# Product order, placement of ternary units, buffers and input layouts in an eight-core attention and FFN kernel

### What does this kernel compute?

```python
xn = layernorm(x)                        # x: (2, 8192, 2048) f32
s = attention(xn, w_qkv, w_proj)         # w: ternary per group of 128, causal, 16 heads, 4 KV heads, rope
gate = silu((xn @ w_gate) * s_gate)      # int8 weights, 2048 x 8192
up = (xn @ w_up) * s_up
ffn = ((gate * up) @ w_down) * s_down    # 8192 x 2048
out = x + s * silu(ffn)
# ternary weight, group of 128:
scale = clip(mean(abs(wg)), 1e-8); w_ternary = clip(round(wg / scale), -1, 1) * scale
```

### What was edited?

The fifth and sixth products of a group change places: c takes its second product (M5) after a wait for S, then b its own (M2) after the wait for U. VectorE and ScalarE read the banks in that new order. A group's ternary units, formerly in a row after Y, stand one after Y, one after the reads of c, the rest at the group's end. U and Y become single buffers; the space holds two more buffers for x's quarters, whose loads are issued three ahead instead of one. The inputs xt, wt, w_gate, w_up and w_down come from the host in the order in which tiles are loaded, so that each partition's part of a load is one stretch. The copies into scr_wtb use two semaphores instead of four, and WK and WV share one.

```diff
-    w_gate = din("w_gate", [D, INTER], I8)
-    w_up = din("w_up", [D, INTER], I8)
-    w_down = din("w_down", [INTER, D], I8)
+    w_gate = din("w_gate", [32, 128, 16, 256], I8)
+    w_up = din("w_up", [32, 128, 16, 256], I8)
+    w_down = din("w_down", [32, 2, 128, 4, 512], I8)
...
-        XH = [at(f"XH{i}", 203776 + 2048 * i, [128, 512], F32) for i in range(2)]
+        XH = [at(f"XH{i}", (203776, 205824, 180224, 182272)[i], [128, 512], F32) for i in range(4)]
...
         def x_piece(i):
             b, k = i // 4, i % 4
-            src = xt[512 * k:512 * (k + 1), 512 * b:512 * (b + 1)] if b < 16 else \
-                xt_own[512 * k:512 * (k + 1), 512 * (b - 16):512 * (b - 15)]
-            return src.rearrange("(k p) t -> p k t", p=128)
+            return xt[b, k]
...
-                    e.dma_start(W[l % 3][:], w.rearrange("(k p) c -> p k c", p=128)[:, :, 256 * pair:256 * (pair + 1)]
-                                ).then_inc(f_wl[l % 3], 16)
+                    e.dma_start(W[l % 3][:], w[pair]).then_inc(f_wl[l % 3], 16)
...
# VectorE, one group
-                for u in ELEMS[n]:
+                for u in ELEMS[n][0:1]:
                     dve_elem(v, u)
...
+                v.tensor_tensor(U[:], U[:], c, ALU.subtract).then_inc(f_v, 1)
+                if mat == 1:
+                    v.wait_ge(f_sil, q + 1)
+                    v.scalar_tensor_tensor(H12[:], c, suc[:, t2:t2 + 1], g[:, 1], ALU.mult, ALU.mult)
+                for u in ELEMS[n][1:2]:
+                    dve_elem(v, u)
+                v.wait_ge(f_m, 7 * n + 6)
+                v.tensor_tensor(Y[:], Y[:], b, ALU.subtract).then_inc(f_w, 1)
...
+                for u in ELEMS[n][2:]:
+                    dve_elem(v, u)
                 if n < 4:
...
# ScalarE, x's quarters
-            if u + 1 < NX:
-                act_qload(s, u + 1)
-            s.wait_ge(x_l[u % 2], 16 * (u // 2 + 1))
+            if u + 3 < NX:
+                act_qload(s, u + 3)
+            s.wait_ge(x_l[u % 4], 16 * (u // 4 + 1))
...
# ScalarE, a gate group
+                    s.wait_ge(f_v, n + 1)
+                    s.activation(g[:, 1], c, AF.Silu, scale=sgc[:, t2:t2 + 1])
+                    for u in QTRS[n][1:]:
+                        act_quarter(s, u)
                     s.wait_ge(f_w, n + 1)
-                    s.activation(g[:, 2], b, AF.Silu, scale=sgc[:, t1:t1 + 1])
+                    s.activation(g[:, 2], b, AF.Silu, scale=sgc[:, t1:t1 + 1]).then_inc(f_silp, 1)
...
# TensorE, one group
+                if n == 0:
+                    t.wait_ge(n_cb, 12)
+                t.wait_ge(f_s3, n + 1)
+                for k in range(8):
+                    op = t.matmul(c, w[:, 8 + k, 128:256], xa[:, 6, k, :], start=False, stop=(k == 7),
+                                  skip_group_check=True)
+                op.then_inc(f_m, 1)
                 t.wait_ge(f_u, n + 1)
                 for k in range(8):
                     op = t.matmul(b, w[:, k, 0:128], xa[:, 5, k, :], start=False, stop=(k == 7),
-                                  skip_group_check=True)
-                op.then_inc(f_m, 1)
-                if n == 0:
-                    t.wait_ge(n_cb, 12)
-                for k in range(8):
-                    op = t.matmul(c, w[:, 8 + k, 128:256], xa[:, 6, k, :], start=False, stop=(k == 7),
                                   skip_group_check=True)
```

More of the change, by code:

```diff
@@ L135, in build_program @@
     xb = din("xb", [S, D], F32)
[L136 to L139, removed]
+    xt = din("xt", [20, 4, 128, 4, 512], F32)
+    wt = din("wt", [10, D, 512], F32)
     x_own = din("x_own", [NOWN, D], F32)
@@ L202, in build_program @@
         S3 = at("S3", 174080, [128, 512], F32)
-        U = [at(f"U{i}", 176128 + 2048 * i, [128, 512], F32) for i in range(2)]
-        Y = [at(f"Y{i}", 180224 + 2048 * i, [128, 512], F32) for i in range(2)]
+        U = at("U", 176128, [128, 512], F32)
+        Y = at("Y", 178176, [128, 512], F32)
         HR = [at(f"HR{i}", 184320 + 2048 * i, [128, 2, 512], BF16) for i in range(2)]
@@ L311, in build_program @@
         f_rp = [sem(f"f_rp{i}") for i in range(4)]
-        f_wp = [sem(f"f_wp{i}") for i in range(4)]
+        f_wp = [sem(f"f_wp{i}") for i in range(2)]
         f_rw = [sem(f"f_rw{i}") for i in range(2)]
@@ L323, in build_program @@
         f_hx = sem("f_hx")
-        x_l = [sem(f"x_l{i}") for i in range(2)]
+        x_l = [sem(f"x_l{i}") for i in range(4)]
         x_c = sem("x_c")
@@ L331, in build_program @@
         k_w = sem("k_w")
-        k_wv = sem("k_wv")
         k_wq = sem("k_wq")
@@ L447, in sp_ffn @@
                     e.dma_start(WK[:], scr_wt[:, :, 2048:2560]).then_inc(k_w, 16)
-                    e.dma_start(WV[:], scr_wt[:, :, 2560:3072]).then_inc(k_wv, 16)
+                    e.dma_start(WV[:], scr_wt[:, :, 2560:3072]).then_inc(k_w, 16)
                     e.wait_ge(x_mt, 1)
@@ L477, in sp_elem @@
             if k < 2:
-                e.wait_ge(f_wp[c % 4], 16 * (c // 4 + 1))
+                e.wait_ge(f_wp[c % 2], 16 * (c // 2 + 1))
                 e.wait_ge(f_ss, 128 * (2 * c + 2))
@@ L664, in pool_ffn @@
                     c = l // 5
[L665 to L668, removed]
+                    if c >= 2:
+                        e.wait_ge(f_wp[c % 2], 16 * (c // 2))
+                    e.dma_start(scr_wtb[c], wt[c]).then_inc(f_wp[c % 2], 16)
         def pool_kvq(e):
@@ L681, in pool_kvq @@
                         e.wait_ge(d_s[j % 3], 16 * (j // 3))
[L682 to L686, removed]
+                    e.dma_start(WD[j % 3][:, 0:4, :], w_down[pair, dq]).then_inc(d_l[j % 3], 16)
                 if j >= 1:
@@ L689, in pool_kvq @@
                     wd = WD[i % 3]
-                    e.wait_ge(d_l[i % 3], 32 * (i // 3 + 1))
+                    e.wait_ge(d_l[i % 3], 16 * (i // 3 + 1))
                     e.tensor_tensor(wd[:, 4], wd[:, 0], wd[:, 3], ALU.add)
@@ L875, in dve_ffn @@
                 v.wait_ge(f_s3, n + 1)
-                v.tensor_tensor(U[st][:], S3[:], b, ALU.add).then_inc(f_u, 1)
+                v.tensor_tensor(U[:], S3[:], b, ALU.add).then_inc(f_u, 1)
                 v.wait_ge(f_m, 7 * n + 3)
                 v.wait_ge(f_u, n + 1)
-                v.tensor_tensor(Y[st][:], U[st][:], a, ALU.add).then_inc(f_y, 1)
+                v.tensor_tensor(Y[:], U[:], a, ALU.add).then_inc(f_y, 1)
                 if n < 4:
@@ L897, in dve_ffn @@
                     dve_sub(v, n - (NG - 4))
+                g = G[q % 2]
+                hb, hx = HR[q % 2], HX
                 v.wait_ge(f_m, 7 * n + 5)
                 v.wait_ge(f_y, n + 1)
-                v.tensor_tensor(Y[st][:], Y[st][:], b, ALU.subtract).then_inc(f_w, 1)
+                v.tensor_tensor(U[:], U[:], c, ALU.subtract).then_inc(f_v, 1)
[6 more added lines that the diff above has]
+                v.tensor_tensor(Y[:], Y[:], b, ALU.subtract).then_inc(f_w, 1)
+                if mat == 1:
+                    v.scalar_tensor_tensor(H21[:], b, suc[:, t1:t1 + 1], g[:, 2], ALU.mult, ALU.mult)
                 v.wait_ge(f_w, n + 1)
-                v.tensor_tensor(d, Y[st][:], d, ALU.add).then_inc(f_c22, 1)
+                v.tensor_tensor(d, Y[:], d, ALU.add).then_inc(f_c22, 1)
                 if mat == 1:
-                    g = G[q % 2]
-                    hb, hx = HR[q % 2], HX
-                    v.wait_ge(f_sil, q + 1)
                     if q >= 2:
                         v.wait_ge(f_hst[q % 2], 16 * (q // 2))
-                    v.scalar_tensor_tensor(H21[:], b, suc[:, t1:t1 + 1], g[:, 2], ALU.mult, ALU.mult)
                     v.wait_ge(f_c22, n + 1)
                     v.scalar_tensor_tensor(hb[:, 1], d, suc[:, t2:t2 + 1], g[:, 3], ALU.mult, ALU.mult)
[L912 to L915, removed]
                 v.wait_ge(f_m, 7 * n + 7)
                 v.wait_ge(f_v, n + 1)
-                v.tensor_tensor(a, U[st][:], a, ALU.add).then_inc(f_c11, 1)
+                v.tensor_tensor(a, U[:], a, ALU.add).then_inc(f_c11, 1)
                 if mat == 1:
@@ L1109, in act_quarter @@
             t = u // 4
-            x = XH[u % 2]
+            x = XH[u % 4]
             if u >= 1:
                 s.wait_ge(x_s, u)
-            if u + 1 < NX:
-                act_qload(s, u + 1)
-            s.wait_ge(x_l[u % 2], 16 * (u // 2 + 1))
+            if u + 3 < NX:
+                act_qload(s, u + 3)
+            s.wait_ge(x_l[u % 4], 16 * (u // 4 + 1))
             if u % 4 == 0:
@@ L1125, in act_qload @@
             t, c = u // 4, u % 4
-            s.dma_start(XH[u % 2][:], xb[128 * t:128 * (t + 1), 512 * c:512 * (c + 1)]).then_inc(x_l[u % 2], 16)
+            s.dma_start(XH[u % 4][:], xb[128 * t:128 * (t + 1), 512 * c:512 * (c + 1)]).then_inc(x_l[u % 4], 16)
         def act_ffn(s):
@@ L1136, in act_ffn @@
             act_turned(s, 7)
-            act_qload(s, 0)
+            for u in range(3):
+                act_qload(s, u)
             for n in range(NG):
@@ L1412, in pe_kvq @@
```

(21 more changed lines are left out.)

### What did one profiled run look like?

One profiled execution on the slowest core, in us unless ns is written; L12 is line 12 of the kernel. 1 busy time (PEld: TensorE's weight loads), 2 busy tenths in 40 slices (PEclk: granted clock), 3 DMA queues, 4 the chain that ended last, 5 costly groups with the idle time before them and its releaser, 6 DMA issues.

```text
span 5238.8 us, 73809 instructions; the slowest of 8 cores (5181.5 to 5238.8 us)
## 1 busy us (share of the span) xinstructions
PE 4418.5 (84%) x20352; PEld 1981.2 (38%) x20352; DVE 3500.6 (67%) x4815; ACT 2400.1 (46%) x4543; POOL 1705.6 (33%) x1499
## 2 busy tenths in 40 slices
PE   4766767877787789878798898999999999999989
PEld 2322323333333334333343343444444444444444
DVE  5544545656566666654455886788888778888855
ACT  4322233333333342112233356776777777677732
POOL 4423223333233343456666831102100210210032
PEclk9888888888898999989899999999999999999999
DMA  7878786767676765569999943324333423443286
GB/s 178 148 154 142 166 165 147 153 159 161 147 167 151 158 157 137 127 150 296 293 298 297 279 152 125 121 103 145 129 121 125 143 105 120 162 145 134 91 266 213
DMA packets 572765, 868.67 MB, mean 166 GB/s; under 512 B 41680, under 2 KB 424656, under 8 KB 543952
## 3 DMA queue, kind: packets, MB, share of 16 engines
q1 hardware_dynamic: 306960, 555.61, 34.2%
q0 software_dynamic: 228544, 241.21, 23.1%
q10 hardware_dynamic: 36864, 67.13, 5.1%
HBM read 646.53 MB, written 247.67 MB: 171 GB/s over the span
## 4 chain that ended last, share of the span: by engine, by line
PE 45%; DVE 16%; DMA 16%; issue 7%; SPq 7%; ACT 4%; POOL 2%; DVEq 2%; ACTq 1%; another core or an unknown queue 1%; POOLq 0%
PE ps L1456 11%; PE ps L1478 6%; PE ps L1517 6%; DMA SBB<-scr_s 6%; DMA MB<-scr_mn 5%; PE ps L1562 4%; PE ps L1396 4%; PE ps L1402 2%; SPq L524 2%; PE ps L1366 2%; PE ps L1369 2%; PE ps L1387 2%; PE ps L1407 2%; PE ps L1436 2%; DVE DN L1032 2%
## 5 line engine op out<-in xcount | busy, mean ns | idle before, releaser
L1285 ACT ACTIVATE P<-ps,nshift 128x1024 bf16<-128x1024 f32 x960 | 1061.0, 1112 | 401.0 <-PE ps L1517 356.4
L1018 DVE TENSOR_TENSOR DN<-DN,P 128x1024 f32<-128x1024 f32 x840 | 1028.8, 1225 | 200.1 <-ACT P L1285 162.7
L1456 PE MATMUL ps<-BC,HC 128*128 128x512 bf16 x3584 | 950.2, 380 | 18.6 <-DMA HC<-scr_h 18.6
L1396 PE MATMUL ps<-A,W 128*128 128x512 bf16 x1024 | 323.4, 473 | 479.4 <-DVE U L876 479.4
L735 POOL TENSOR_TENSOR P<-P,mask 128x128 bf16<-128x128 bf16 x256 | 140.2, 568 | 1536.9 <-ACT P L1289 1404.8
L1517 PE MATMUL ps<-QB,KT 128*128 128x512 bf16 x1920 | 572.9, 380 | 9.6 <-DMA QB<-scr_q 6.4
L1478 PE MATMUL ps<-P,VT 128*128 128x512 bf16 x1920 | 571.5, 379 | 2.0 <-DVE YO L1004 1.9
L1456 PEld LDWEIGHTS ps<-BC,HC 128*128 128x128 bf16 x3584 | 348.2, 98 | 428.3 <-issue 26.2
L1170 ACT ACTIVATE G<-ps,sgc 128x512 f32<-128x512 f32 x64 | 44.0, 687 | 895.8 <-DVE Y L900 895.7
L1396 PEld LDWEIGHTS ps<-A,W 128*128 128x128 bf16 x1024 | 111.3, 113 | 661.6 <-issue 590.7
L651 POOL TENSOR_TENSOR WX<-W 128x1024 bf16<-128x1024 bf16 x70 | 148.2, 2117 | 605.1 <-DVE HX L930 399.6
(11 more groups left out here) (200 smaller groups left out, 7643.8 us busy)
## 6 DMA issues: line engine op xcount, KB each, us to landing
BC<-scr_wd SPq DMA_DIRECT2D x112, 1024.0 KB, 6.4
XH<-xb ACTq DMA_DIRECT2D x256, 256.0 KB, 4.4
PX<-xt SPq DMA_DIRECT2D x64, 1024.0 KB, 19.1
scr_wd<-WD POOLq DMA_DIRECT2D x64, 896.0 KB, 12.0
HC<-scr_h SPq DMA_DIRECT2D x56, 1024.0 KB, 12.8
scr_h<-HX SPq DMA_DIRECT2D x64, 640.0 KB, 5.1
W<-w_gate POOLq DMA_DIRECT2D x35, 1024.0 KB, 9.6
W<-w_up POOLq DMA_DIRECT2D x35, 1024.0 KB, 7.9
```

Of the source, the lines that this page charges most:

```text
L1018: v.tensor_tensor(dn[:], dn[:], P[j % 6][:], ALU.add).then_inc(v_acc, 1)
L1285: s.activation(P[j % 6][:], wide, AF.Exp, bias=bias).then_inc(a_exp, 1)
L1396: op = t.matmul(b, w[:, k, 0:128], xa[:, 5, k, :], start=False, stop=(k == 7), skip_group_check=True)
L1456: op = t.matmul(bank(6 + gi % 2), HC[ch % 5][:, k % 8, 128 * ts:128 * (ts + 1)], BC[cw % 5][:, k % 8, :], start=(k == 0), stop=(k == 31))
```

### What were the times without the change?

| | |
|---|---|
| Time, median of 3 runs | 5538.36 us (5244.69 to 5628.81) |
| Profiled execution, its own time | 5240.5 us |
| Its span, slowest core | 5238.8 us (cores from 5181.5) |
| Busy: TensorE, VectorE, ScalarE, GpSimd | 84%, 67%, 46%, 33% |
| Granted TensorE clock, mean | 0.931 to 0.935 over the cores |
| DMA | 868.67 MB in 572765 packets, 424656 of them listed under 2 KB |

### Did it help?

Run time went down by 4.0%.

The changed kernel took 5139.36 us in the median of 4 runs (5004.1 to 5502.09), the kernel before 5391.52 us in 4 (5231.17 to 5628.81). These medians hold executions in which the cores of one die ran at a lower granted clock; without those the ratio is 0.9599, interval 0.9501 to 0.9698. So the kernel became about 4% faster, where 4,850 us, a gain of 7.4% over the profiled run, was forecast. The profiled execution after took 5041.8 us, its slowest core a span of 5040.2 us.

A forecast was written before the change was run, and what follows sets the result against it. TensorE's waits for a late U and slow matmuls put about 600 us at stake in the first stage; 390 gained there and 25 in the second take 5,240 to about 4,830 us. Predicted 4,850 us, range 4,690 to 5,130.

The forecast's parts named there:

- The forecast mechanism: First stage: VectorE waits 311.2 us for SBB, three units in a row with loads two ahead, so U is late.
- I take both DMA waits as nearly gone: First stage: VectorE's 311.2 us for SBB and ScalarE's 193.6 + 107.0 us for x's quarters nearly vanish.
- VectorE's own work: First stage, up groups with three units: 16.6 us against TensorE's 12 plus 1.7 slack; about 220 us stays.
- slow matmuls: First stage: matmuls behind TensorE's stops take 473 and 411 ns instead of 380, over 1,024 each, another 127 us.
- the 390 forecast for it: First stage: of about 600 us at stake about 220 stays, so 390 us are gained.
- The second stage was to give 25 us: Second stage: DMA engines full, TensorE at 83%; longer packets may give 25 us.
- The way to the slower side: First stage: M5 needs ScalarE's copy one product earlier; 64 x 1.9 = 121 us lost, 5,360 us; chance of slower 0.02.

### Why was the prediction right in direction and wrong in size?

**The main cause of the gain, about 4% (ratio to the kernel before 0.9599, 0.9501 to 0.9698, where 4,850 us had been forecast, a gain of 7.4%), is that the ternary units of a group no longer stand in a row.** With them put back in a row, and all else of the change kept, the ratio was 0.9878 and the first stage ended at 2244 us on the median core, against 2289 before and 2085 with the change: 159 of its 205 us. With the units apart and only the products in the old order it ended at 2131 us, 158 us sooner than before (x's buffers and the layouts, which were in that run too, gave this stage nothing when they were put back alone). The single buffers for U and Y and the shared semaphores were not put back in any run.

The forecast mechanism was that VectorE stands for the broadcast scales of the third unit, cannot form U in time, and TensorE stands with it. The runs bear it out in part. VectorE's wait for the scales fell from 311.2 to 146.6 us with the change and was 364.8 us with the units in a row. But its waits for small transfers of all three kinds (scales, rows of weights, the store of HX) only fell from 372.5 to 321.7 us, since the other two grew from 61.3 to 175.1. Over the same stage its waits for ScalarE's copy S fell from 140.5 to 49.2 us and those for TensorE's products from 343.0 to 221.0. So units set apart may also fill time in which VectorE stood for other engines; how much of the gain is that, and how much is scales that come in time, was not told apart. What is clear is which stops went: TensorE's waits for U of 12 us and less fell from 280 to 117 us (median core), those over 12 us from 184 to 168.

**The product order gives a smaller part, as forecast.** It was credited with one product, 1.7 us, of slack for each U. With the old order alone put back the first stage ended at 2131 us, 46 us later, and TensorE's waits for U were 346.8 us in 47 instead of 292.6 in 41, each by one trace; the two ratios, 0.9664 and 0.9599, have intervals that overlap.

**Four buffers for x's quarters were credited with a share and gave none.** The prediction took ScalarE's waits for x as a reason for a late U. With loads one ahead ScalarE waited 391.7 us for x again and the first stage ended at 2073 us, no later than with the change. VectorE's wait for S was 44.0 us in that run and 49.2 with the change, so these waits lay beside the path once the units stood apart. Whether they did so with the units in a row was not tried.

**The step that failed is "I take both DMA waits as nearly gone".** It took the waits for the unit's scales and for x's quarters to be a matter of how far ahead the loads are issued, and left only about 220 us, for VectorE's own work with the slow matmuls behind its stops. For x's quarters that held (300.6 us, then 63.7). For the scales it did not, and TensorE kept 292.6 us of waits for U with some 54 us of slow matmuls behind them, 347 us. A large part came from ten copies, issued by GpSimd in the same stage, that each turn 4 MB of f32 weights into 2 MB of bf16 in DRAM. While one of them ran the DMA share was 0.94 to 1.04 at 110 to 125 GB/s, one issue of SyncE took 23.75 us, and a store of HX issued at 654.75 us held VectorE until 693.46, far more than the 6 us of lead that the forecast gave a unit's load. On the slowest core a stop of 14.6 to 28.8 us follows nine of the copies, 183 of the 292.6 us that TensorE still waits for U. Such stops stand in the trace of before (21.6, 26.5, 13.9, 22.7 us behind the copies issued at 477, 672, 872 and 1035 us); the sum of 479.4 us in 64 waits, with a longest of 26.5, hid that they were of two kinds.

With each copy cut to a sixteenth of its rows (so that the units worked on other rows' weights) the waits for U were 148.1 us, none over 11.3, the first stage ended at 1913 us and the ratio was 0.9245 (0.9195 to 0.9295). The copies' work, 172 us (2085 - 1913), is the term that the forecast did not have. With that work left out 376 us are off the first stage, next to the 390 forecast for it. That agreement is in part luck: VectorE still waited 85.7 us for scales and 42.8 for the store of HX in that run, so the 220 us that the forecast gave to VectorE's own work were not measured by themselves. Cut into four pieces each, with no byte less, the copies gave back only about 40 us of it (2046 against 2087 us on the four cores compared), with the longest stop about halved. The store of HX above had been issued before SyncE's long issue began, so it did not stand behind that one; whether late transfers wait for room on the DMA engines or for the memory, and whether the copies of the other cores count, was not told apart.

**The second stage was to give 25 us and gave 6** (897 to 891 us, median of the eight cores, which lie 869 to 912 us apart after the change). The argument was that its DMA engines are full and packets grow longer. They did grow, 572,765 packets became 362,205, and the DMA share there was 1.07 before and 1.02 with the change. With all inputs laid out as before, and all else of the change kept, the one comparable run took 5035.04 us, inside the 5004.1 to 5041.77 of the changed kernel. In its trace the second stage took 904 us on the four cores compared, against 881 with the change and 900 before, but the first stage ended at 2070 us against 2087. So the layouts may give the second stage some 20 us and take as much from the first; in the time they are worth nothing that these runs show. The Trainium skill, page "DMA: Bandwidth & Descriptors", section "Specifications", asks for at least 512 B a transfer for line rate; no run here tests that, since the packets under 512 B were hardly changed (41,680 and 40,656).

**The way to the slower side did not come.** The product M5 now waits for S one product earlier, and 121 us were feared from it, which would have made 5,360 us; these waits were 18.2 us in 4. But with the units in a row they were 196.6 us, while ScalarE stood 926.4 us before a silu for VectorE (629.4 with the change): the new order does little harm only while VectorE is not later than it is here.

### What carries over to other kernels?

Before a wait for a small load is put down to its prefetch distance, list its stops by time and lay them beside the issues of the large transfers: a few long stops, each behind a large copy, wanted less copying here, and pieces helped little (172 and about 40 us). Give the parts of a side job that need a fresh load each places apart (159 us here); more buffers for the units' own loads, with the units in a row, would be the other way, and were not tried. A wait of an engine beside the path (ScalarE's 391.7 us for x with loads one ahead) can go or come without moving the end.

### What did the hardware show that was not expected?

With a copy from DRAM to DRAM with a change of type under way, next to a smaller one and other loads, the DMA share was 0.94 to 1.04 at 110 to 125 GB/s, while the second stage moved 293 GB/s at 1.02; and one DMA issue of SyncE took 23.75 us against a median of 0.385. The Trainium skill's page "DMA: Bandwidth & Descriptors", section "Queues, rings and completion order", says that an engine takes turns between its queues a packet at a time. By that rule a small transfer is slowed beside a copy and not shut out; no run here shows single packets, so whether VectorE's wait of 27.26 us for one store of HX was such turns is open.
